# Eight tiles of x loaded at once, and two products between the transposes of stage 12

## The chip, the cores and the metric

The kernel runs on the eight cores of one Trainium2 chip, each with its own 2048 tokens. The time is the device time of the slowest core in microseconds (us). Each core has TensorE (PE, matmuls; PEld are its weight loads), VectorE (DVE), ScalarE (ACT), GpSimd (POOL) and SyncE (SP, which here only starts transfers). Transfers of SP, of ACT and of POOL go through three queues to the same 16 DMA engines.

## The reference

A pre-layernorm layer: attention, then a ternary-weight feed-forward part. Cut to what matters:

```python
x = x + attn(_layernorm(x), Wq, Wk, Wv, Wo)   # 16 heads of 64; blocks of 64 and 16 global keys
x = x + ffn(_layernorm(x), w_gate, w_up, w_down)
# attn: q, k, v = hidden @ W.T; softmax(q k^T / 8 + mask) v; out @ Wo.T      (float32)
# ffn:  down(silu(gate(x)) * up(x)), each a product of activations rounded to
#       8 bits with weights rounded to -1, 0, 1 by the mean of their |w|
```

## The kernel before, in words

x comes in 16 tiles of 128 tokens by 1024 features. Each tile is loaded into one of five buffers `xin`, normalised in place (DVE takes the statistics, L853 to L858; ACT the two functions of the variance, L1251 and L1253; DVE applies them, L869), transposed by eight PE transposes (L445) into two banks `pb`, and copied out by ACT (L1267 to L1277) and DVE (L880 to L892) into `xw`. Tiles 0 to 3 of a half give the blocks A11 and A12; tiles 4 to 7 give A22 and, with DVE, S3 and S1; from these POOL computes S2 and S4 (`x_sums`, L1489 and L1492, two adds for each of these four tiles). The work has two halves of eight tiles.

The projections run in 24 stages g, 12 to each half, in turn V, Q, K. A stage multiplies 1024 tokens with 256 columns by Strassen-Winograd's scheme: seven products s = 0 to 6 of four matmuls each (`prod_mm`, L462; one such float32 matmul of 512 columns is two records in the trace). `ORDER` (L28) gives each product's inputs: product 0 needs only A11, product 2 only A12, product 1 needs S2, which is whole when the last `x_sums` of the half is done. ACT takes bank 0 out after product 0 (`evac`, L1286) before product 2 adds to it. POOL loads each stage's weights (`w_load`, L1463, 1 MB) and computes four sums of them (`w_sums`, L1470 to L1478). In the V stages from the fourth on, the attention of four groups of tokens is spread over the seven slots of the stage: `scores` (L518, L526), a softmax on DVE, ACT and POOL (L1498), `p_transposes` (L545) and `values` (L564), the last of them in slot 6. The result of a group goes out by ACT (L1307) and a POOL transfer (L1503), and ACT waits for the landing of the store before last before it fills that buffer again.

Beside this a stream of 96 weight tiles of the feed-forward part (512 KB each) runs twice through four buffers `tr`: in stages 0 to 11 ACT adds up their absolute values (L1380), in stages 12 to 23 DVE scales and ACT rounds them (L1076, L1389) and SP stores them. `tiles_at(g, s)` says which tile a slot takes: eight to a stage in the first half, and in stage 12 the tiles 96 to 103 in slots 1 to 6. SP loads a tile when ACT is done with the one four before it. All orders are written out by hand, the engines meet by semaphores, and each engine works in order: `pT` counts transposed half tiles, `pP` finished products, `xs_g` the `x_sums`, `x_ld` landed tiles of x.

At the start SP loads tiles 0, 2 and 4 and ACT 1 and 3. Tiles 5, 6 and 7 go into the buffers of 0, 1 and 2, and each waits for the transposes of the tile before it there (L329). POOL loads the weights of stage 0 when tile 1 has landed and those of stage 1 when tile 4 has. DVE takes the statistics of tile j + 1 before it normalises tile j, and PE begins the products 0 and 2 of stage 0 between the transposes of tiles 4 to 7. In stage 12 the tiles 12 to 15 are transposed with one matmul of product 0 behind each.

Of the kernel before, what the change touches and what calls it, by code (L numbers as in the profile page):

```python
# [53 lines left out]
def build_nc():  # L54
# [5 lines left out]
    x_h = din("x", [T, D])  # L60
# [17 lines left out]
    with stack:  # L78
# [111 lines left out]
        x_ld = [sem("x_ld%d" % i) for i in range(5)]  # L190
        w_ld = [sem("w_ld%d" % i) for i in range(2)]
# [130 lines left out]

        with nc.Block() as blk:
# [108 lines left out]
            def _(t):  # L432
                def x_transposes(j):

                    t.wait_ge(xn_d, j + 1)
                    b0 = 4 + 2 * (j % 2)
                    if j == 8:
                        t.wait_ge(kg_d, 4)
                    if j >= 2:
                        prev = j - 2  # L440
                        t.wait_ge(xt_a, acts_of(prev))
                        if decs_of(prev):
                            t.wait_ge(xt_d, decs_of(prev))
                    for c in range(8):
                        mi = t.transpose(  # L445
                            pb[b0 + c // 4][:, (c % 4) * 128:(c % 4 + 1) * 128],
                            xin[j % 5][:, c * 128:(c + 1) * 128], eye)
                        if c % 4 == 3:
                            mi.then_inc(pT, 1)
# [184 lines left out]
                for g in range(NG):  # L634
                    kind, u = "VQK"[g % 3], g // 3
                    for s in range(7):
# [22 lines left out]
                        prod_mm(g, s, 1)  # L659
# [6 lines left out]
                        prod_mm(g, s, 2)  # L666
# [9 lines left out]
                        prod_mm(g, s, 3)  # L676
# [173 lines left out]
            def _(v):  # L850
# [11 lines left out]
                def x_stats(j):  # L862
                    v.wait_ge(x_ld[j % 5], 16 * (j // 5 + 1))
                    stats(j, xin[j % 5]).then_inc(st_d, 1)

                def x_norm(j):

                    v.wait_ge(ln_a, j + 1 + (1 if j >= 8 else 0))
                    v.tensor_scalar(xin[j % 5][:, 0:1024], xin[j % 5][:, 0:1024],  # L869
                                    mv[:, 2 * j:2 * j + 1], rstd[:, j:j + 1],  # L870
                                    ALU.subtract, ALU.mult).then_inc(xn_d, 1)
# [23 lines left out]
                def evac(g, s):  # L895
# [4 lines left out]
                    v.wait_ge(pP, 7 * g + (3 if g == 0 and s == 1 else s + 1))  # L900
# [67 lines left out]
                for g in range(NG):  # L968
                    kind, u = "VQK"[g % 3], g // 3
                    for s in range(7):  # L970
                        if s:
                            evac(g, s - 1)
                        elif g:
                            evac(g - 1, 6)
# [274 lines left out]
            def _(a):  # L1249
# [30 lines left out]
                def evac(g, s):  # L1280
# [6 lines left out]
                    if s == 2:  # L1287
                        a.wait_ge(pP, 7 * g + (3 if g else 2))
# [57 lines left out]
                for g in range(NG):  # L1346
                    kind, u = "VQK"[g % 3], g // 3
                    for s in range(7):
                        if s in (1, 3) and (g or s == 3):
                            evac(g, s - 1)  # L1350
                        if g == 12 and s == 0:
# [3 lines left out]
                            x_evac(13)  # L1355
                            x_evac(14)
# [94 lines left out]
            def _(p_):  # L1451
# [89 lines left out]
                p_.wait_ge(x_ld[1], 16)  # L1541
                w_load(0)
                p_.wait_ge(x_ld[4], 16)
# [172 lines left out]
```

## Time and profile before

| | us |
|---|---|
| median of three runs (lowest, highest) | 1717.52 (1713.22, 1889.51) |
| the profiled execution's own time | 1711.06 |
| its span, slowest core (4) | 1709.5 |
| spans of the eight cores | 1700.5 to 1709.5 |
| PE busy in it | 1637.8, 96% |
| DVE, ACT, POOL busy | 786.6, 539.0, 326.7 |

All rows below are of core 4, the slowest, if they don't say otherwise. A row "A <- B" of the waits says that A sat idle until B had finished. Busy shares are averages over stages of different kinds; the wait of PE in a stage says what bounds that stage.

### The profile page before, as it was taken

The page shows a single profiled execution, that of the slowest core. Times are in us where ns is not written, and L with a number is a line of the kernel's source. Part 1 is how long each engine was busy: PE and PEld are TensorE (multiplying, and loading weights), DVE is VectorE, ACT ScalarE, POOL GpSimd, SP SyncE. Part 2 cuts the span into 40 slices and gives each one's busy share as a digit, 9 for nine tenths or more (in the row PEclk, how much of TensorE's full clock was granted, in tenths as well). Part 3 has the DMA queues.
Part 4 walks back from the last instruction along what each step waited for, and adds up shares of the span by engine and source line. Part 5 has one row for each costly group of instructions (what it writes and reads, how often), then busy time and mean ns, then how long its engine had stood idle before and what let it go on. Part 6 is the DMA issues. An engine that isn't in the chain of part 4 may idle for free.

```text
span 1709.5 us, 24704 instructions; the slowest of 8 cores (1700.5 to 1709.5 us)
## 1 busy us (share of the span) xinstructions
PE 1637.8 (96%) x8290; PEld 792.1 (46%) x8290; DVE 786.6 (46%) x1466; ACT 539.0 (32%) x866; POOL 326.7 (19%) x282
## 2 busy tenths in 40 slices
PE   4999999998999999997999999999999999999996
PEld 3445454544545454543444444444444444444443
DVE  6223232346353444544566664444444444444443
ACT  2434454443444454542111122222222222222221
POOL 3313232324222233325444300000000000000000
PEclk9999999998999999998999999999999999999999
DMA  7666757473887979694434460000000000000000
GB/s 244 198 202 162 216 152 241 132 225 122 204 274 157 280 183 265 185 287 182 123 145 144 148 223 24 26 25 25 26 25 25 25 25 25 25 25 25 26 25 25
DMA packets 64314, 218.01 MB, mean 128 GB/s; under 512 B 7088, under 2 KB 19632, under 8 KB 59072
## 3 DMA queue, kind: packets, MB, share of 16 engines
q1 hardware_dynamic: 54176, 166.75, 32.0%
q0 software_dynamic: 9408, 48.24, 10.0%
q10 hardware_dynamic: 608, 1.45, 0.3%
q8 instruction: 70, 1.15, 0.3%
q14 instruction: 52, 0.43, 0.1%
HBM read 176.57 MB, written 37.75 MB: 125 GB/s over the span
## 4 chain that ended last, share of the span: by engine, by line
PE 82%; DMA 8%; issue 3%; POOL 2%; DVE 2%; ACT 1%; DVEq 1%; SPq 0%; ACTq 0%; POOLq 0%
PE pb L462 27%; PE pb L782 25%; PE pb L804 13%; PE pb L707 10%; DMA tr<-wu 2%; PE pb L564 2%; PE pb L842 2%; DMA wb<-wq 2%; PE pb L545 1%; DMA tr<-wd 1%; DMA xin<-x 1%; DMA ctx_scr<-ct 1%; DMA tr<-wg 1%; PE pb L526 1%; POOL sb L1498 1%
## 5 line engine op out<-in xcount | busy, mean ns | idle before, releaser
L462 PE MATMUL pb<-xw,wb 128*128 128x512 f32 x1344 | 617.3, 602 | 8.9 <-POOL xw L1492 6.7
L462 PEld LDWEIGHTS pb<-xw,wb 128*128 128x128 f32 x1344 | 243.8, 192 | 263.3 <-issue 259.6
L804 PE MATMUL pb<-wd,hqt 128*128 128x512 fp8e4 x1024 | 241.9, 379 | 8.5 <-ACT hqt L1446 7.0
L782 PE MATMUL pb<-wu,aqt 128*128 128x512 fp8e4 x1024 | 243.4, 381 | 2.2 <-DVE sc L1242 2.2
L782 PE MATMUL pb<-wg,aqt 128*128 128x512 fp8e4 x1024 | 242.1, 379 | 2.0 <-ACT sil L1434 1.2
L707 PE MATMUL pb<-wo,cx 128*128 128x512 f32 x448 | 199.5, 597 | 0.3 <-DVE xr L1109 0.3
L1446 ACT COPY hqt<-pb 128x512 bf16<-128x512 bf16 x128 | 74.9, 585 | 375.3 <-PE pb L842 375.3
L804 PEld LDWEIGHTS pb<-wd,hqt 128*128 128x128 bf16 x1024 | 99.5, 98 | 128.6 <-issue 9.8
L782 PEld LDWEIGHTS pb<-wu,aqt 128*128 128x128 bf16 x1024 | 100.4, 98 | 124.0 <-issue 4.2
L1389 ACT ACTIVATE to<-tr,cf 128x1024 fp8e4<-128x1024 f32 x96 | 109.2, 1147 | 117.3 <-DVE tr L1076 117.1
L782 PEld LDWEIGHTS pb<-wg,aqt 128*128 128x128 bf16 x1024 | 95.1, 98 | 94.9 <-issue 3.1
L1434 ACT ACTIVATE sil<-pb,sc 128x512 f32<-128x512 f32 x128 | 87.8, 687 | 154.4 <-PE pb L782 154.3
L707 PEld LDWEIGHTS pb<-wo,cx 128*128 128x128 f32 x448 | 83.1, 191 | 95.5 <-issue 95.1
L1237 DVE SCALAR_TENSOR_TENSOR hhb<-pb,sc,sil 128x512 f32<-128x512 f32 x64 | 47.9, 749 | 140.8 <-PE pb L782 140.8
L1076 DVE TENSOR_SCALAR tr<-tr,sc 128x1024 f32<-128x1024 f32 x96 | 78.0, 821 | 70.5 <-DMA tr<-wu 29.8
L1237 DVE SCALAR_TENSOR_TENSOR hha<-pb,sc,sil 128x512 f32<-128x512 f32 x64 | 47.9, 749 | 134.0 <-PE pb L782 126.2
L1380 ACT ACTIVATE tr<-tr 128x1024 f32<-128x1024 f32 x96 | 100.7, 1051 | 21.1 <-DMA tr<-wg 8.3
L1204 DVE TENSOR_SCALAR hq<-yt 128x512 bf16<-128x512 f32 x128 | 54.7, 427 | 21.4 <-PE pb L842 2.1
L1498 POOL TENSOR_TENSOR sb<-sb,sc 128x640 f32<-128x640 f32 x32 | 43.0, 1344 | 107.3 <-DVE sc L950 106.8
L1251 ACT ACTIVATE sc<-sc 128x1 f32<-128x1 f32 (+1 forms) x33 | 6.7, 203 | 179.8 <-DVE sc L858 179.8
L921 DVE TENSOR_TENSOR vt<-pb,u 128x512 f32<-128x512 f32 x24 | 16.6, 692 | 90.0 <-PE pb L462 90.0
L1470 POOL TENSOR_TENSOR wb<-wb 128x512 f32<-128x512 f32 x24 | 30.6, 1274 | 142.1 <-DMA wb<-wk 77.7
(134 smaller groups left out, 1429.8 us busy)
## 6 DMA issues: line engine op xcount, KB each, us to landing
tr<-wg SPq DMA_DIRECT2D x64, 512.0 KB, 6.0
tr<-wu SPq DMA_DIRECT2D x64, 512.0 KB, 6.7
tr<-wd SPq DMA_DIRECT2D x64, 512.0 KB, 5.5
wb<-wv POOLq DMA_DIRECT2D x8, 1024.0 KB, 8.2
wb<-wq POOLq DMA_DIRECT2D x8, 1024.0 KB, 8.3
wb<-wk POOLq DMA_DIRECT2D x8, 1024.0 KB, 14.4
ctx_scr<-ct POOLq DMA_DIRECT2D x32, 256.0 KB, 5.8
cx<-ctx_scr POOLq DMA_DIRECT2D x8, 1024.0 KB, 10.6
```

What stands on the lines that cost most here:

```text
L462: mi = t.matmul(pb[BANK[bank]][:, 0:512], wt_[:, off:off + 128], xw[:, a_slot * 2048 + kc * 512: a_slot * 2048 + (kc + 1) * 512], start=fi ...
L707: mi = t.matmul(pb[BANK[bank]][:, 0:512], cx[i % 2][:, off:off + 128], wo7[:, w0:w0 + 512], start=(kc == 0 and s in (0, 1, 3, 4)), stop=(k ...
L782: mi = t.matmul(pb[bank][:, 0:512], aqt[:, kc * 2048 + c * 128: kc * 2048 + (c + 1) * 128], wt_[n // 2][:, kc * 1024 + (n % 2) * 512: kc * ...
L804: mi = t.matmul(pb[4 + half][:, 0:512], hqt[j % 3][:, q * 128:(q + 1) * 128], wd[kc // 8][:, (kc % 8) * 1024 + half * 512: (kc % 8) * 1024 ...
L1076: v.tensor_scalar(tr[i % 4][:, 0:1024], tr[i % 4][:, 0:1024], mw[:, 3 + k:4 + k], CMAG, ALU.mult, ALU.add).then_inc(tn_d, 1)
L1204: v.tensor_single_scalar(hq[n % 4][:, 0:512], yt[n % 2][:, 0:512], -CMAG, ALU.add).then_inc(hq_d, 1)
L1237: v.scalar_tensor_tensor(hsl, pb[2 + n % 2][:, 0:512], sgu[:, 2 * c + 1:2 * c + 2], sil[j % 3][:, 0:512], ALU.mult, ALU.mult)
L1380: a.activation(buf, buf, AF.Abs, accum_out=absac[:, i:i + 1]).then_inc(tn_a, 1)
L1389: a.activation(to[i % 4][:, 0:1024], buf, AF.Sign, bias=negc, saturate=False).then_inc(tn_a, 1)
L1434: a.activation(sil[j % 3][:, 0:512], pb[n % 2][:, 0:512], AF.Silu, scale=sgu[:, 2 * c:2 * c + 1]).then_inc(si_a, 1)
L1446: a.copy(hqt[k % 3][:, 0:512], pbh[6 + n % 2][:, 0:512]).then_inc(ht_a, 1)
L1498: p_.tensor_tensor(ap, ap, sc_bcast(221 + 8 * (q % 2), 8), ALU.mult).then_inc(nm_g, 1)
```

## The change

The tiles 5, 6 and 7 go into `tr0`, `tr1` and `tr2`, with semaphores of their own (`x5_ld`), and are loaded without a wait right behind tile 4. The first three weight tiles, which used to be loaded into these buffers early, now wait for the transposes of tiles 5, 6 and 7. The loads of tiles 8 to 12 stay behind them in SP's order, and none of these waits for more than that any more, as their buffers hold tiles 0 to 4. POOL loads stage 0's weights when tile 4 has landed and stage 1's when tile 7 has.

In stage 12, slot 0 now has the products 0 and 2, two matmuls behind the transposes of each tile, and `prod_waits` comes behind the first transposes. Product 1 stays in slot 1, the products 3 to 6 move up to slots 2 to 5, and slot 6 has only the attention's part. The evacuations on ACT and DVE move along.

```diff
             def _(e):
                 def x_load(j):
-                    if j >= 5:
-                        e.wait_ge(pT, 2 * (j - 5) + 2)
+                    if 5 <= j < 8:
+                        e.dma_start(tr[j - 5][:, 0:1024],
+                                    x_h.ap()[j * 128:(j + 1) * 128, :]
+                                    ).then_inc(x5_ld[j - 5], 16)
+                        return
+                    if j >= 8:
+                        last = j - 5 if j >= 13 or j < 10 else j - 10
+                        e.wait_ge(pT, 2 * last + 2)
...
                 def tern_load(i):
                     if i >= 4:
                         e.wait_ge(tn_a, i - 3)
+                    elif i < 3:
+                        e.wait_ge(pT, 2 * (5 + i) + 2)
...
                         if g == 12 and s == 0:
-                            prod_waits(g, s)
                             for kc in range(4):
                                 x_transposes(12 + kc)
-                                prod_mm(g, s, kc)
+                                if kc == 0:
+                                    prod_waits(g, 0)
+                                if kc == 2:
+                                    prod_waits(g, 2)
+                                prod_mm(g, kc // 2 * 2, 2 * (kc % 2))
+                                prod_mm(g, kc // 2 * 2, 2 * (kc % 2) + 1)
...
-                        prod_waits(g, s)
-                        prod_mm(g, s, 0)
+                        ps = s if g != 12 or s == 1 else s + 1 if s < 6 else None
+                        if ps is not None:
+                            prod_waits(g, ps)
+                        if ps is not None:
+                            prod_mm(g, ps, 0)
...
@@ DVE, one slot earlier in stage 12 @@
-                        if s:
+                        if g == 12:
+                            if s >= 2:
+                                evac(g, s if s > 2 else 1)
+                        elif s:
                             evac(g, s - 1)
...
@@ ACT @@
                             x_evac(13)
+                            evac(g, 0)
                             x_evac(14)
...
@@ POOL @@
-                p_.wait_ge(x_ld[1], 16)
+                p_.wait_ge(x_ld[4], 16)
                 w_load(0)
-                p_.wait_ge(x_ld[4], 16)
+                p_.wait_ge(x5_ld[2], 16)
                 w_load(1)
```

SP at the start of the program, before (`xin_57` to `xin_61` are the five buffers, `tr_62` to `tr_65` the four):

```order
L330 DMA xin_61<-x 128x1024
L330 DMA xin_57<-x 128x1024 [waits pT]
L330 DMA xin_58<-x 128x1024 [waits pT]
L330 DMA xin_59<-x 128x1024 [waits pT]
L337 DMA tr_62<-wg 128x1024
L337 DMA tr_63<-wg 128x1024
L337 DMA tr_64<-wg 128x1024
L330 DMA xin_60<-x 128x1024 [waits pT]
L330 DMA xin_61<-x 128x1024 [waits pT]
```

and with the change:

```order
L341 DMA xin_61<-x 128x1024
L334 DMA tr_62<-x 128x1024
L334 DMA tr_63<-x 128x1024
L334 DMA tr_64<-x 128x1024
L350 DMA tr_62<-wg 128x1024 [waits pT]
L350 DMA tr_63<-wg 128x1024 [waits pT]
L350 DMA tr_64<-wg 128x1024 [waits pT]
L341 DMA xin_60<-x 128x1024 [waits pT]
L341 DMA xin_61<-x 128x1024 [waits pT]
```

The wait has moved from the three tiles of x to the three weight tiles behind them. PE where stage 12 begins (`pb4` to `pb7` take the transposes, `pb0` the products), before:

```order
L445 MATMUL pb5<-cf_43,xin2_59 128x128 x4
L462 MATMUL pb0<-xw_50,wb0_51 128x512
L445 MATMUL pb6<-cf_43,xin3_60 128x128 x4
L445 MATMUL pb7<-cf_43,xin3_60 128x128 x4
L462 MATMUL pb0<-xw_50,wb0_51 128x512
L445 MATMUL pb4<-cf_43,xin4_61 128x128 x4
```

and with the change:

```order
L458 MATMUL pb5<-cf_43,xin2_59 128x128 x4
L475 MATMUL pb0<-xw_50,wb0_51 128x512 x2
L458 MATMUL pb6<-cf_43,xin3_60 128x128 x4
L458 MATMUL pb7<-cf_43,xin3_60 128x128 x4
L475 MATMUL pb0<-xw_50,wb0_51 128x512 x2
L458 MATMUL pb4<-cf_43,xin4_61 128x128 x4
```

Each tile's transposes have two matmuls behind them in place of one. PE at the end of stage 12 (`pb6` takes the transposes of the last group, `pb7` its values, `pb3` the last product, `wb1_52` is stage 13), before:

```order
L545 MATMUL pb6<-cf_43,sb0_70 80x128 x4
L462 MATMUL pb2<-xw_50,wb0_51 128x512
L462 MATMUL pb3<-xw_50,wb0_51 128x512 x2
L564 MATMUL pb7<-pts10_75,vp_55 64x64 x8
L564 MATMUL pb7<-pts11_76,vp_55 64x64 x8
L462 MATMUL pb3<-xw_50,wb0_51 128x512 x2
L462 MATMUL pb0<-xw_50,wb1_52 128x512 x4
```

and with the change:

```order
L558 MATMUL pb6<-cf_43,sb0_70 80x128 x4
L475 MATMUL pb3<-xw_50,wb0_51 128x512
L577 MATMUL pb7<-pts10_75,vp_55 64x64 x8
L577 MATMUL pb7<-pts11_76,vp_55 64x64 x8
L475 MATMUL pb0<-xw_50,wb1_52 128x512 x4
```

Between the last transposes and the last values stands one matmul in place of three.

## Rows read from the trace of the kernel before

**Rows 1.** Spans of the cores: us and mean granted clock, the slowest and the fastest.

```profile
core 4: 1709.5 us, clock 0.990
core 5: 1700.5 us, clock 0.989
```

**Rows 2.** Table by stretch: busy us (count) of each engine, granted clock, DMA share, GB/s.

```profile
12.00:15.00 3.00, 0.86 (x4) 0.89 (x5) 2.85 (x7) 0.41 (x2) 1.23 (x2) 1.00 0.50 135
...
50.70:395.50 344.80, 344.76 (x1796) 167.19 (x1794) 111.92 (x210) 149.51 (x284) 88.97 (x84) 1.00 0.66 193
398.90:402.30 3.40, 3.40 (x12) 2.26 (x12) 2.08 (x5) 0.89 (x3) 0.13 (x1) 0.52 1.01 357
412.50:419.40 6.90, 5.95 (x39) 3.00 (x40) 0.21 (x2) 0.00 (x0) 6.73 (x6) 0.51 0.01 2
```

**Rows 3.** PE's waits, 0 to 60 us and 355 to 430: us, times, longest.

```profile
PE pb L462 <- POOL xw L1492: 4.4, 1, 4.4
...
PE pb L445 <- ACT xw L1267: 3.1, 1, 3.1
PE pb L462 <- POOL xw L1492: 2.4, 1, 2.4
```

**Rows 4.** In order of time, 0 to 60 us: start, us, what, x records [idle before].

```profile
11.98 0.70 POOL L1463 DMA_DIRECT2D wb<-wv  x1 [11.28 <-DMA xin<-x]
14.29 0.55 POOL L1463 DMA_DIRECT2D wb<-wq  x1 [1.61 <-DMA xin<-x]
19.62 1.27 POOL L1470 TENSOR_TENSOR wb<-wb 128x512 f32<-128x512 f32 x1 [4.78 <-DMA wb<-wv]
26.68 0.69 DVE L853 BATCH_NORM_STATS2 sc<-xin 128x6 f32<-128x512 f32 x1 [5.25 <-DMA xin<-x]
33.53 1.27 POOL L1489 TENSOR_TENSOR xw<-xw 128x512 f32<-128x512 f32 x1 [8.53 <-DVE xw L892]
38.16 1.66 POOL L1489 TENSOR_TENSOR xw<-xw 128x512 f32<-128x512 f32 x1 [1.95 <-DVE xw L892]
46.87 8.80 PE L462 MATMUL pb<-xw,wb 128*128 128x512 f32 x16 [4.36 <-POOL xw L1492]
47.98 1.05 ACT L1380 ACTIVATE tr<-tr 128x1024 f32<-128x1024 f32 x1
```

**Rows 5.** DMA issues at 12, 14.3 and 16.1 us: count, size, us to landing.

```profile
wb<-wv POOLq DMA_DIRECT2D x1, 1024.0 KB, 7.5
...
wb<-wq POOLq DMA_DIRECT2D x1, 1024.0 KB, 11.6
...
xin<-x SPq DMA_DIRECT2D x1, 512.0 KB, 10.4
```

**Rows 6.** DMA queues, 18 to 20 us: packets, MB, share (q0 POOL's, q1 SP's).

```profile
q0 software_dynamic: 78, 0.52, 76.5%
...
q1 hardware_dynamic: 1, 0.00, 2.9%
```

**Rows 7.** In order of time, around the start of stage 12.

```profile
402.17 1.58 POOL L1489 TENSOR_TENSOR xw<-xw 128x512 f32<-128x512 f32 x1 [5.49 <-DVE xw L892]
411.83 1.26 POOL L1492 TENSOR_TENSOR xw<-xw 128x512 f32<-128x512 f32 x1
```

**Rows 8.** In order of time, around the start of stage 13.

```profile
446.37 0.58 ACT L1307 COPY ct<-pb 128x512 f32<-128x512 f32 x1 [5.38 <-DMA ctx_scr<-ct]
447.69 1.15 PE L564 MATMUL pb<-pts,vp 80*64 80x64 f32 x32 [1.41 <-ACT pts L1300]
467.83 1.28 DVE L1076 TENSOR_SCALAR tr<-tr,sc 128x1024 f32<-128x1024 f32 x1 [4.54 <-DMA tr<-wg]
469.85 10.54 PE L462 MATMUL pb<-xw,wb 128*128 128x512 f32 x24 [0.17 <-DVE u L910]
```

**Rows 9.** ACT in order of time, stage 1.

```profile
72.27 0.58 ACT L1286 COPY e<-pb 128x512 f32<-128x512 f32 x1 [11.16 <-PE pb L462]
```

**Rows 10.** Chain that ended last, towards the end of stage 23: start, us, what.

```profile
758.93 20.30 DMA tr<-wd
```

More of the change, by code:

```diff
@@ L190, in build_nc @@
         x_ld = [sem("x_ld%d" % i) for i in range(5)]
+        x5_ld = [sem("x5_ld%d" % i) for i in range(3)]
         w_ld = [sem("w_ld%d" % i) for i in range(2)]
@@ L321, in tern_dst, with xbuf @@
             return td_scr.ap()[:, kc * 1024:(kc + 1) * 1024]
+        def xbuf(j):
+            return tr[j - 5] if 5 <= j < 8 else xin[j % 5]
         with nc.Block() as blk:
@@ L446, in x_transposes @@
                             pb[b0 + c // 4][:, (c % 4) * 128:(c % 4 + 1) * 128],
-                            xin[j % 5][:, c * 128:(c + 1) * 128], eye)
+                            xbuf(j)[:, c * 128:(c + 1) * 128], eye)
                         if c % 4 == 3:
@@ L654, in _ @@
                         q0 = 4 * (u - 1)
-                        prod_waits(g, s)
-                        prod_mm(g, s, 0)
+                        ps = s if g != 12 or s == 1 else s + 1 if s < 6 else None
[3 more added lines that the diff above has]
+                            prod_mm(g, ps, 0)
                         if att and 2 <= s <= 5:
                             p_transposes(q0 + s - 2, 0)
-                        prod_mm(g, s, 1)
+                        if ps is not None:
+                            prod_mm(g, ps, 1)
                         if att and s < 4:
@@ L665, in _ @@
                             v_transposes(u, s - 1)
-                        prod_mm(g, s, 2)
+                        if ps is not None:
+                            prod_mm(g, ps, 2)
                         if att and 2 <= s <= 5:
@@ L675, in _ @@
                             x_transposes(5 + s)
-                        prod_mm(g, s, 3)
+                        if ps is not None:
+                            prod_mm(g, ps, 3)
                         if kind == "K" and s == 0 and u < 4:
@@ L862, in x_stats @@
                 def x_stats(j):
-                    v.wait_ge(x_ld[j % 5], 16 * (j // 5 + 1))
-                    stats(j, xin[j % 5]).then_inc(st_d, 1)
+                    if 5 <= j < 8:
+                        v.wait_ge(x5_ld[j - 5], 16)
+                    else:
+                        v.wait_ge(x_ld[j % 5], 16 * (1 if j < 5 else (j + 2) // 5))
+                    stats(j, xbuf(j)).then_inc(st_d, 1)
                 def x_norm(j):
                     v.wait_ge(ln_a, j + 1 + (1 if j >= 8 else 0))
-                    v.tensor_scalar(xin[j % 5][:, 0:1024], xin[j % 5][:, 0:1024],
+                    v.tensor_scalar(xbuf(j)[:, 0:1024], xbuf(j)[:, 0:1024],
                                     mv[:, 2 * j:2 * j + 1], rstd[:, j:j + 1],
@@ L899, in evac @@
                         return
-                    v.wait_ge(pP, 7 * g + (3 if g == 0 and s == 1 else s + 1))
+                    v.wait_ge(pP, 7 * g + (3 if g % 12 == 0 and s == 1 else s + 1))
                     if s == 1:
@@ L970, in _ @@
                     for s in range(7):
-                        if s:
+                        if g == 12:
+                            if s >= 2:
+                                evac(g, s if s > 2 else 1)
+                        elif s:
                             evac(g, s - 1)
-                        elif g:
+                        if g not in (0, 13) and s == 0:
                             evac(g - 1, 6)
@@ L1287, in evac @@
                     if s == 2:
-                        a.wait_ge(pP, 7 * g + (3 if g else 2))
+                        a.wait_ge(pP, 7 * g + (3 if g % 12 else 2))
                         if kind == "V" and g:
@@ L1348, in _ @@
                     for s in range(7):
-                        if s in (1, 3) and (g or s == 3):
+                        if g == 12:
+                            if s == 1:
+                                evac(g, 2)
+                        elif s in (1, 3) and (g or s == 3):
                             evac(g, s - 1)
```

## The prediction

> **What bounds the kernel now.** I read the spans first: the slowest core is 9 us above the fastest [rows 1], so what counts is what core 4 and its like do. Its time is 1711.06 us for a span of 1709.5; the median of the runs shown, 1717.52, stands 6.5 us above that execution. Next the table by stretch: from 50.7 to 395.5 us PE is busy for 344.76 of 344.80 us at the full clock [rows 2]. So between the two places that the change touches PE is the bound, and it must inherit whole what the first place gives, as long as nothing else comes too late. PE's waits name the two places. In the first 60 us it sits idle 4.4 us at product 1 of stage 0, until POOL's last sum; at stage 12 it sits idle 3.1 us until ACT has the last A11, and 2.4 us until POOL's last sum again [rows 3]. Both are ends of one chain, load of x, normalise, transpose, copy out, two POOL adds a tile. I followed it backwards in order of time.
>
> **The start.** DVE began the statistics of tile 5 at 26.68, after 5.25 us of idle time until the tile landed [rows 4]; without that wait they begin at 21.4: that load could not start before tile 0's transposes, at 16.1, and then took 10.4 us [rows 5]. The change takes this wait away, if the tile lands by 21.4. The loads of tiles 0 to 4 were in at about 14.25 (POOL issues wq at 14.29 on that landing [rows 4]). Behind tile 4 SP's queue now goes on with tiles 5 to 7 at once. The weights of stage 0 are issued at 14.3 in place of 11.98, and the first of their data took over two us to flow, so SP's queue has the DMA engines nearly alone until about 16.5, enough for tile 5 and half of tile 6 (0.79 MB in 2.2 us at 357 GB/s, which the engines reached in a busy stretch [rows 2]). Tile 5 is thus in by about 16 and costs nothing.
>
> For the rest it matters how the queues share. Between 18 and 20 us, tile 5's load being two us old, POOL's queue moved 78 packets and SP's one [rows 6]. I read that as: weights in flight hold back tiles of x. Then wv lands 7.5 us after its issue, as before [rows 5], at 21.8; tile 6 by 23; tile 7 by about 24.3. DVE needs tile 6 at about 23.8 and tile 7 at about 27.6, estimated from its pace of some 2.5 us a tile, and more once it also copies transposes out. So DVE never waits, and the whole chain of tiles 4 to 7 comes 5.3 to 5.6 us earlier: S1 of tile 4 (33.53 before) at 28.0, S1 of tile 5, for which POOL waited until 38.16 [rows 4], at 32.7.
>
> Now POOL. It issues wq only when tile 7 has landed, and wq stands ahead of the stage 0 sums in its order: sums from 24.9 to 30.3 (four of 1.27 us with what lies between them, 5.4 us). They used to be done at 25.0 (19.62 + 5.4), 8.5 us before the first x sum at 33.53 [rows 4]. That first x sum could now start at 28.0, and starts at 30.3; its pair ends at 33.0, and the second pair, ready at 32.7, loses 0.3 to 0.5. From 38.16 to the start of product 1 at 46.87 it was 8.7 us of POOL adds; 33.1 + 8.7 = 41.8. **The start gives 46.87 - 41.8 = 5.1 us**, bounds 5.5 (tile 7 in early) and 1.2 (below). The Trainium skill, "DMA: Bandwidth & Descriptors", section "Queues, rings and completion order", says that each DMA engine takes turns between the queues that have work, a packet at a time; by that rule tiles 6 and 7 would share with wv, be in by 21, and the start would give 5.4. The rows are against an even turn, and the difference is 0.3 us.
>
> What goes late in exchange: the first three weight tiles. They are now issued with the three transposes, at about 29.6, 32.6 and 35.2 by the shifted chain, and used from about 39 (some 3.5 us ahead of the fourth, which was used at 47.98 [rows 4]); they are in time if the third lands in about 5 us. Tiles 8 to 12 (2.6 MB, 7.3 us at 357 GB/s [rows 2]) then go out in one block and the fourth weight tile stands behind them: issued at 37.5, landed at about 47.8, where ACT now wants it at 42.5. ACT waits 5 us. Behind it in ACT's order are four or five more weight tiles and then the copy that PE needs, L1286 of stage 1, at 72.27 before after 11.16 us of idle time [rows 9]. That idle time is the cover: it takes the 5 us and leaves 6. Cost nothing. Half way through stage 1 the stream is as far as before, and as the DMA engines are busy for only 0.66 of the time to 395.5 [rows 2], the 5.1 us stay.
>
> **Stage 12.** Waiting for A11 behind tile 12's transposes in place of ahead of them lets these run 3.1 us earlier [rows 3], on the heels of stage 11. ACT's A11 copy ends when it did, at about 398. ACT then finds tile 12 ready, and DVE's S1 of tile 12, which released POOL before, is bound by DVE's own work ahead of it and comes some 1.5 us earlier. POOL starts at 400.6 in place of 402.17 and has eight adds in a row, to 413.09 before [rows 7], 10.9 us. Do the added matmuls hold it up? A product matmul is 0.86 us at full clock (24 records in 10.54 us, two to a matmul [rows 8]), a tile's transposes 0.9. From 398.2 on PE does matmuls and transposes of 2.6 us a tile, POOL 2.65: tile 15 is transposed at 406, POOL gets to it at 408.6. No. So product 1 begins at 411.8 in place of 413.45, 1.6 us, with four matmuls (3.4 us) already done: **PE is 5.1 us ahead there.**
>
> Then it is held back twice. At slot 6 the last `values` waited 1.41 us for ACT, who had waited 5.38 us for a store to land [rows 8]. ACT and the store are tied to the slots, that is they come 1.6 us earlier and no more, while PE now has one matmul ahead of it and not three: it gets there 3.4 us earlier, waits 3.2 us, and leaves slot 6 with 3.4 us of its 5.1 left. And in stage 13 at slot 5 PE waits for L910, which stands behind a weight tile that DVE waits 4.54 us for [rows 8]. DVE was done 0.17 us after PE had come there. This stream is also only 1.6 us earlier, so PE waits again and keeps 1.6 + 0.2 = **1.8 us from stage 12**. Bounds: 5.0 if the stream also catches up (3.4 and the 1.6 below), 0.1 if the clock falls at slot 6. The clock: after the 3.1 us of idle time PE ran 3.4 us at half speed, and after the waits at 408 to 413 it ran 5.95 us so [rows 2], 3 us lost. The gap is now 2.9 us in place of 4.7 (with the small matmul in it), so about half of that may go, the 1.6; I count none, as the new 3.2 us at slot 6 can cost 1.7, half of the 3.4 us that followed the 3.1 of idle time. The Trainium skill, "TensorE: Matmul & The Clock Gate", section "Why this matters for your kernels", warns of idle gaps between bursts of matmuls because the array falls back to half rate; by that rule the gap at slot 6 costs 1.7 us and stage 12 gives 0.1.
>
> From there on every stage is driven by PE's counts or by ACT's, all are earlier by the same time, and so is the wait at the end of stage 23 where a weight tile took 20.3 us to land [rows 10]. Sum: 5.1 + 1.8 = 6.9 us; 1711.06 - 6.9 = 1704.2 for such an execution, and 1717.5 - 6.9 = **1710.6** against the median. Two per cent, about what a measurement of this kernel can tell from no change, is 34 us.
>
> **Rivals.** *PE keeps it all* (the wait for L910 was only 0.17 us long, so DVE may have more room than one execution shows): 5.1 + 5.0 = 10.1 us, 1707.4. Against it is that the slowest core sets the time. *The weights come late.* wv now competes with tiles 5 to 7. If it takes 11.6 us as wq did [rows 5], it lands at 25.9, the sums end at 31.3, the first x pair at 34.0, 1.3 us behind, and product 1 of stage 0 with it; if SP's queue holds it back for as long as POOL's held back tile 5, some 4 us in all, it lands at 29, and 1.2 us of the 5.5 stay. Together with the clock falling at slot 6 (0.1 for stage 12) the total is 1.3 to 4.2: 1713.3 to 1716.2. *Slower*: the block of tiles 8 to 12 chokes the weight stream at the start. If its loads took 20.3 us each, as at the end of stage 23 [rows 10], the fourth would land at 57.8, the eighth, which waits for ACT to be done with it, at 79.3 and the ninth at about 82; L1286 of stage 1 comes behind the ninth, at 83. Before, it came at 72.27 [rows 9] and PE used it one product later, at about 76: 7 us lost, 1.8 of it given back by stage 12, 1722.7. It decides from the point at which L1286 comes later than 78. The DMA engines' share of 0.66 from there on [rows 2] speaks against it. *The change does nothing at the start* (1717.5 - 1.8 = 1715.7), since DMA bandwidth is the true bound there: all tiles of x, both weights and the weight tiles are the same bytes; but the engines were half idle from 12 to 15 us [rows 2], and tiles 8 to 12 are not needed before stage 10.
>
> **How the numbers follow.** Forecast 0.50, PE keeps it all 0.20, late weights or nothing at the start 0.22, slower 0.06, outside all this 0.02. The runs of one kernel scatter by 2 to 4 us around their median, and the middle case has 1.8 us of unknown clock to each side: 1702 to 1720 holds the first three cases with that scatter. All cases lie within 2% of 1717.5: within 0.96, faster 0.02, slower 0.02 for what I haven't thought of.
>
> **What would show it.** DVE's wait for xin at L853 gone at tile 5; S2's last sum 5 us earlier; product 1 of stage 0 near 41.8. POOL's first x sum right behind the last weight sum. ACT idle about 5 us for the fourth weight tile, and still idle ahead of L1286 in stage 1. In stage 12 PE's first transposes without a wait, product 1 about 6.7 us earlier than 413.45 on core 4, a wait of 3 us at the last `values`, and a new wait of 1.5 to 2 us for L910 in stage 13. It is wrong if tiles 6 or 7 come late for DVE, if wv lands after 24, or if stage 13 has no wait.

## The result, and the profile after

| | us |
|---|---|
| before, median of 22 runs (lowest, highest) | 1715.49 (1709.93, 1900.32) |
| changed, median of 22 runs (lowest, highest) | 1710.52 (1705.12, 1901.59) |
| ratio, 95% interval | 0.9972 (0.9962 to 0.9982) |
| that is | 4.8 us less (3.1 to 6.5) |
| profiled execution: own time, span of the slowest core (0) | 1708.48, 1706.9 |

In some executions the cores of a die, or two of them, show a lower granted clock and longer spans (on the chip of `e6_slot1_free` to `e9_light_change` cores 4 to 7 in all of them, at 0.93 or less), so the ratios leave such executions out, and the mean spans below are taken over those dies alone whose four cores were all above 0.985, with the standard error over these dies.

The forecast was 1710.6 us and 6.9 us less. The time came out, the difference is two thirds of the forecast, and the sum behind it is right in some terms only. I go through the profile in the order of the prediction; if nothing else is said, it is of core 4, as the rows of before are.

The spans first (us, mean granted clock):

```profile
core 0: 1706.9 us, clock 0.992
...
core 4: 1704.1 us, clock 0.989
```

Core 4 is 5.4 us shorter than in [rows 1], while core 0, at 1702.2 before, is 4.7 us longer. One core of one execution isn't enough to judge a change of 5 us; below I use means over the eight cores too.

**The start**, in order of time: start, us, engine, line, what, records, and in brackets the idle time ahead and what ended it.

```profile
14.77 0.70 POOL L1496 DMA_DIRECT2D wb<-wv  x1 [14.07 <-DMA xin<-x]
...
20.36 1.01 POOL L1496 DMA_DIRECT2D wb<-wq  x1 [4.88 <-DMA tr<-x]
20.43 0.81 DVE L895 TENSOR_SCALAR xin<-xin,sc 128x1024 f32<-128x1024 f32 x1
21.16 0.69 DVE L876 BATCH_NORM_STATS2 sc<-tr 128x6 f32<-128x512 f32 x1
...
23.16 1.26 POOL L1503 TENSOR_TENSOR wb<-wb 128x512 f32<-128x512 f32 x1 [1.80 <-DMA wb<-wv]
23.33 1.64 DVE L895 TENSOR_SCALAR xin<-xin,sc 128x1024 f32<-128x1024 f32 x1 [0.38 <-issue]
24.57 1.53 POOL L1506 TENSOR_TENSOR wb<-wb 128x512 f32<-128x512 f32 x1
...
26.64 1.23 DVE L895 TENSOR_SCALAR tr<-tr,sc 128x1024 f32<-128x1024 f32 x1
...
27.29 1.73 POOL L1511 TENSOR_TENSOR wb<-wb 128x512 f32<-128x512 f32 x1
...
29.27 1.27 POOL L1522 TENSOR_TENSOR xw<-xw 128x512 f32<-128x512 f32 x1 [0.26 <-DVE xw L918]
...
42.61 2.04 PE L475 MATMUL pb<-xw,wb 128*128 128x512 f32 x2 [4.36 <-POOL xw L1525]
```

The statistics of tile 5 begin at 21.16 without a wait, in place of 26.68 after 5.25 us [rows 4]. Tile 7 is in at 20.3, since POOL issues wq on it, and wv lands at 23.1, 8.3 us after its issue. But the two normalisations (L895) of tiles 4 and 5 last 1.64 and 1.23 us, in place of 0.81 as the row at 20.43 does: at that very time POOL adds up the weights of stage 0, and its own adds are stretched too, to 1.53 and 1.73. So the first x sum, 33.53 before, comes at 29.27, and product 1 of stage 0 at 42.61, in place of 46.87 [rows 4]. POOL waited for DVE there (0.26 us); its own weight sums were done.

The queues from 15 to 18 us (q1 is SP's, q0 POOL's: packets, MB, share):

```profile
q1 hardware_dynamic: 249, 0.88, 88.0%
...
q0 software_dynamic: 1, 0.01, 1.6%
```

wv was issued at 14.77, and to 18 us its queue moved one packet. By then most of tiles 5 to 7 was through.

ACT in the first stages, in order of time:

```profile
43.68 1.06 ACT L1413 ACTIVATE tr<-tr 128x1024 f32<-128x1024 f32 x1 [1.36 <-DMA tr<-wg]
54.02 1.06 ACT L1413 ACTIVATE tr<-tr 128x1024 f32<-128x1024 f32 x1 [8.71 <-DMA tr<-wg]
...
69.23 0.58 ACT L1315 COPY e<-pb 128x512 f32<-128x512 f32 x1 [3.45 <-PE pb L475]
```

The third weight tile is 1.36 us late for ACT and the fourth 8.7. Nobody feels it: at the copy of stage 1 that PE needs, ACT still has 3.45 us to spare, of the 11.16 in [rows 9]. From the table by stretch (busy us and count of PE, PEld, DVE, ACT, POOL, then the granted clock, DMA share, GB/s):

```profile
50.70:355.00 304.30, 304.30 (x1663) 147.81 (x1662) 90.22 (x171) 134.72 (x249) 81.47 (x78) 1.00 0.72 195
...
409.00:413.60 4.60, 4.45 (x39) 2.16 (x39) 1.03 (x2) 0.45 (x1) 3.06 (x3) 0.64 0.02 4
444.00:448.00 4.00, 4.00 (x12) 1.69 (x9) 0.75 (x1) 3.65 (x4) 1.87 (x3) 0.57 1.03 119
```

PE is busy without a gap to 355 us. What is lost on core 4 between the two places is clock: PE alone, by stretch behind product 1 (busy us, granted clock, DMA share, GB/s),

```profile
46.00:48.00 2.00, 2.00 (x4) 0.50 1.01 336
48.00:50.00 2.00, 2.00 (x6) 0.88 0.97 299
```

it stays at the lower level (1.2 GHz) until 48.5, some 6 us from the start of product 1, behind its 4.36 us of idle time. Before, PE was at full clock again some 4 us after that start. That takes 1.2 of core 4's 4.26 us; on the mean of the cores the way from product 1 of stage 0 to the end of stage 11 is equally long (348.6 and 349.0 us).

**Stage 12.** PE in order of time, then its waits from 385 to 500 us (us in total, times, longest):

```profile
392.68 1.06 PE L458 MATMUL pb<-cf,xin 128*128 128x128 f32 x8 [0.26 <-ACT xw L1296]
...
409.15 2.63 PE L475 MATMUL pb<-xw,wb 128*128 128x512 f32 x4 [0.34 <-POOL xw L1525]
```

```profile
PE pb L577 <- ACT pts L1329: 3.2, 1, 3.2
...
PE pb L475 <- ACT xw L1296: 1.4, 1, 1.4
PE pb L558 <- ACT pts L1329: 0.9, 1, 0.9
```

Of the 3.1 us ahead of tile 12's transposes 0.3 are left and 1.4 have come behind them; the 2.4 for POOL at product 1 [rows 3] are 0.3. POOL's block of adds:

```profile
397.89 1.58 POOL L1522 TENSOR_TENSOR xw<-xw 128x512 f32<-128x512 f32 x1 [4.24 <-DVE xw L918]
...
407.53 1.26 POOL L1525 TENSOR_TENSOR xw<-xw 128x512 f32<-128x512 f32 x1
```

It lasts 10.9 us, as in [rows 7], so the added matmuls don't hold it up. Then the forecast's new wait is there: 3.2 us at the last `values` (L577), for ACT (in order of time)

```profile
441.73 0.58 ACT L1336 COPY ct<-pb 128x512 f32<-128x512 f32 x1 [5.43 <-DMA ctx_scr<-ct]
```

which waits for a store, as in [rows 8]. In 444 to 448, right behind it, the granted clock is 0.57. But on cores 1, 5 and 7 there is no wait at the last `values`. They wait in stage 13 instead, 1.9 to 3.3 us for DVE's sum `u` (L936, L910 before), here core 1's (the same view, 385 to 480 us):

```profile
PE pb L475 <- DVE u L936: 3.3, 1, 3.3
```

The mean over the eight cores of one execution of each kernel, us:

| | before | after | earlier by |
|---|---|---|---|
| product 1 of stage 0 | 45.7 | 42.0 | 3.6 |
| end of stage 11 | 394.3 | 391.0 | 3.3 |
| product 1 of stage 12 | 412.1 | 407.8 | 4.3 |
| end of stage 13's transposes of v, ahead of the wait for `u` | 465.6 | 459.8 | 5.7 |
| first scores of block 28 (stage 23's end) | 778.3 | 775.2 | 3.1 |
| span | 1705.0 | 1701.7 | 3.4 |

So 5.7 us are gained by stage 13, and over two of them are gone again before the attention ends. Core 0 shows it most: 3.0 us early at stage 13, 5.2 us late at block 28. PE's waits from 470 to 790 us on core 0, before:

```profile
PE pb L518 <- DVE kt L921: 9.0, 1, 9.0
PE pb L545 <- POOL sb L1498: 3.9, 3, 2.6
```

and after:

```profile
PE pb L531 <- DVE kt L947: 11.3, 1, 11.3
PE pb L558 <- POOL sb L1531: 6.5, 3, 3.4
PE pb L475 <- DVE u L936: 1.6, 2, 1.0
PE pb L577 <- ACT pts L1329: 0.8, 1, 0.8
```

12.9 us have become 20.2. The long one is at the scores of block 28, and DVE, for which it waits, waits itself for two weight tiles (DVE in order of time, after, core 4):

```profile
768.51 0.75 DVE L1105 TENSOR_SCALAR tr<-tr,sc 128x1024 f32<-128x1024 f32 x1 [7.04 <-DMA tr<-wd]
774.05 0.75 DVE L1105 TENSOR_SCALAR tr<-tr,sc 128x1024 f32<-128x1024 f32 x1 [4.78 <-DMA tr<-wd]
```

### The profile page after: what moved, and what is told of

Read it like the earlier page. It is cut to its first block, busy times and chain, and to the rows that moved or that the text cites. A ratio compares the mean times of both kernels' runs of the same rounds, so it can differ in the third digit from the quotient of the medians.

```text
span 1706.9 us, 24704 instructions; the slowest of 8 cores (1695.0 to 1706.9 us)
## 1 busy us (share of the span) xinstructions
PE 1637.0 (96%) x8290; PEld 791.3 (46%) x8290; DVE 790.6 (46%) x1466; ACT 539.1 (32%) x866; POOL 329.6 (19%) x282
## 4 chain that ended last, share of the span: by engine, by line
PE 83%; DMA 7%; DVE 3%; issue 2%; POOL 2%; ACT 1%; DVEq 1%; SPq 0%; ACTq 0%; POOLq 0%
PE pb L475 27%; PE pb L805 25%; PE pb L827 13%; PE pb L730 11%; DMA tr<-wu 2%; PE pb L577 2%; DMA wb<-wq 2%; PE pb L865 2%; DMA tr<-wd 1%; PE pb L558 1%; DMA ctx_scr<-ct 1%; DMA tr<-wg 1%; PE pb L539 1%; DVEq L878 1%; POOL xw L1522 1%
## 5 line engine op out<-in xcount | busy, mean ns | idle before, releaser
L1233 DVE TENSOR_SCALAR hq<-yt 128x512 bf16<-128x512 f32 x128 | 54.6, 427 | 21.4 <-PE pb L865 2.1
```

The lines of the kernel that those rows point to most:

```text
L1233: v.tensor_single_scalar(hq[n % 4][:, 0:512], yt[n % 2][:, 0:512], -CMAG, ALU.add).then_inc(hq_d, 1)
```

## Experiments

Three questions came out of this. Which part of the change gave what? Did POOL's weight sums slow DVE down at the start? And is it the weight stream that took back what PE had gained?

Beside the ratios of the slowest core I use the mean span of the cores; that doesn't hang on which core happens to be slowest.

**One part alone.** `e1_front` has the change of the loads and buffers, and stage 12 as before. Against the changed kernel, cut:

```diff
                         if g == 12 and s == 0:
+                            prod_waits(g, s)
                             for kc in range(4):
                                 x_transposes(12 + kc)
-                                if kc == 0:
-                                    prod_waits(g, 0)
...
+                                prod_mm(g, s, kc)
```

> The change at the start alone, stage 12 as before. Theory (the two parts add): product 1 of stage 0 begins 3.6 us earlier than before in the mean of the cores, as in the changed kernel, and the whole is 3.5 us faster (3 to 4.5). Rival (the weight stream of stages 13 to 23 eats what comes early, whichever part brings it): 0 to 2 us faster, with PE's idle time from 460 to 790 us longer by the rest.

`e2_stage12` has stage 12's new order on the kernel before; the loads wait as they did. Against the changed kernel, cut:

```diff
-                    if 5 <= j < 8:
-                        e.dma_start(tr[j - 5][:, 0:1024],
...
+                    if j >= 5:
+                        e.wait_ge(pT, 2 * (j - 5) + 2)
```

> The change in stage 12 alone, the start as before. Theory: the first v transposes' end in stage 13 is 1.5 to 2 us earlier relative to stage 12's first transposes' place, so 1.3 us faster in the whole (0.5 to 2). Rival (the last values' bare wait and the clock that falls behind it cost what the four early matmuls give): no change or up to 1 us slower.

`e3_change` is the changed kernel itself on the same chip (no edit).

> The changed kernel itself, on the chip of the two halves. Theory: 4.8 us faster than before, the sum of the two halves within 1.5 us. Rival (the stream is the limit): clearly less than their sum.

| same chip | median | ratio (95%) | mean span (dies) | against before |
|---|---|---|---|---|
| before | 1713.98 | | 1705.9 ± 0.3 (64) | |
| `e1_front` | 1711.38 | 0.9984 (0.9972 to 0.9997) | 1703.5 ± 0.4 (20) | -2.4 |
| `e2_stage12` | 1713.83 | 0.9998 (0.9982 to 1.0014) | 1704.6 ± 0.7 (21) | -1.3 |
| `e3_change` | 1712.56 | 0.9995 (0.9975 to 1.0015) | 1702.2 ± 0.6 (21) | -3.7 |

By the slowest core, only the start's part is told from nothing. By the mean span the two parts, 2.4 and 1.3, add up to the 3.7 of the whole, but the 1.3 of stage 12 is less than twice its error and could be nothing. `e1_front` lies between its theory (3.5) and its rival (0 to 2). The repeat of the changed kernel does not show a gain by its ratio (-4.3 to +2.6 us); its interval overlaps that of the first comparison, whose -4.8 is the better measured number. In the first comparison the changed kernel has a mean span of 1701.7 ± 0.4 (37 dies), some 4 us below the kernel before on the two chips where that one's cores are on record (1705.9 and 1705.5). The steps inside say more. `e1_front` has product 1 of stage 0 at 41.6 on the mean of the cores, 4.1 us early, and ends 2.4 us early: the start too loses part of its gain on the way. Stage 12's order gives more alone than behind an early start: from the end of stage 11 to the end of stage 13's transposes the cores need 71.3 us before, 67.0 in `e2_stage12`, but 68.8 in the change and 68.1 in `e3_change` (means of the eight cores of one execution). And from the end of stage 11 to product 1 of stage 12 it is 17.8 us in both kernels with the old order, and 16.8 in all that have the new one (`e2_stage12`, `e3_change`, `e4_split_sums` and the change, to 0.05 us). The wait in stage 13 is in the waits of `e1_front` as well (core 1):

```profile
PE pb L458 <- ACT xw L1283: 3.0, 1, 3.0
...
PE pb L475 <- DVE u L926: 2.3, 1, 2.3
```

It needs no new order in stage 12, then. Four cores of the kernel before have it too (0.2 to 3.4 us), and seven of `e1_front` (0.9 to 2.6).

**POOL against DVE at the start.** `e4_split_sums` is the changed kernel with only two of the four weight sums ahead of the x sums; `e13_sums_last` has all four behind them:

```diff
-                w_sums(0)
+                w_sums(0, 0)          # first two (e13_sums_last: not here)
                 for j in range(4, 8):
                     x_sums(j)
+                w_sums(0, 1)          # the other two (e13_sums_last: all four)
```

> The changed kernel with the last two of stage 0's four weight sums put behind the eight x sums on POOL (products 4 and 6 need them, not product 1). Theory (POOL's weight sums run against DVE's normalising of tiles 4 and 5 and slow it: 1.64 and 1.23 us in place of 0.81): one of the two long ones goes or shrinks, S1 of tile 4 comes 0.4 to 0.8 us earlier, product 1 of stage 0 with it, and the whole is 0.5 us faster than the changed kernel. Rival (DVE is late for another reason, ACT's or the landing of the tiles): no change.

> The changed kernel with all four weight sums of stage 0 behind the eight x sums, so that POOL does nothing while DVE normalises tiles 4 and 5. Theory (POOL's adds against DVE's tensor_scalar): both take 0.81 us on all cores, and S1 of tile 4 ends 6.6 us after the statistics of tile 5 begin, as before, in place of 7.75. Product 1 of stage 0, which needs two of the sums, starts about 1.5 us later than in the changed kernel. Rival (DVE late for ACT or a landing): 7.75 us stays.

`e4_split_sums`: 1713.93, ratio 0.9989 (0.9973 to 1.0006), mean span 1702.8 ± 0.6, no better than the change (1702.2 ± 0.6). `e13_sums_last` is read for its first 45 us alone. In order of time, core 4 of `e4_split_sums`:

```profile
21.97 1.26 POOL L1512 TENSOR_TENSOR wb<-wb 128x512 f32<-128x512 f32 x1 [2.63 <-DMA wb<-wv]
22.69 1.08 DVE L895 TENSOR_SCALAR xin<-xin,sc 128x1024 f32<-128x1024 f32 x1 [0.37 <-issue]
23.37 1.53 POOL L1515 TENSOR_TENSOR wb<-wb 128x512 f32<-128x512 f32 x1
...
25.45 0.81 DVE L895 TENSOR_SCALAR tr<-tr,sc 128x1024 f32<-128x1024 f32 x1
```

and of `e13_sums_last`:

```profile
22.36 0.81 DVE L895 TENSOR_SCALAR xin<-xin,sc 128x1024 f32<-128x1024 f32 x1 [0.39 <-issue]
24.84 0.81 DVE L895 TENSOR_SCALAR tr<-tr,sc 128x1024 f32<-128x1024 f32 x1
...
43.11 7.18 PE L475 MATMUL pb<-xw,wb 128*128 128x512 f32 x12 [7.08 <-POOL wb L1515]
```

Mean of the eight cores, us:

| | normalise tile 4 | normalise tile 5 | statistics of tile 5 to S1 of tile 4 | product 1 |
|---|---|---|---|---|
| before | 0.81 | 0.81 | 6.6 | 45.7 |
| change | 1.46 | 1.26 | 7.75 | 42.0 |
| `e3_change` | 1.53 | 1.24 | 7.8 | 41.9 |
| `e4_split_sums` | 1.26 | 0.81 | 7.1 | 41.5 |
| `e13_sums_last` | 0.81 | 0.81 | 6.7 | 43.6 |

Where a weight sum runs beside a normalisation, that one is long; where none does, it is 0.81 on every core. This is shown, then: the weight sums cost the start's chain 1.1 us. Before, they ran from 19.6 to 25 [rows 4], on core 4 in DVE's idle 5.25 us, where they met nothing; on core 0 they stretched the normalisations of tiles 2 and 3 to 1.43 and 1.24 us, ahead of the same wait, which hid it. The wait that the change removes was also their cover. The Trainium skill, "SBUF — State Buffer", section "Who interferes with whom", says that `tensor_scalar` can run in a mode that needs the ports which DVE shares with GpSimd, and that the one that starts first keeps them for its whole instruction; the trace agrees, with 0.81 becoming 1.64 and POOL's 1.27 becoming 1.73 where they overlap. `e13_sums_last` also shows why they can't simply go behind: product 1 needs two of them and waits 7.1 us. Splitting them gives 0.4 to 0.5 us at product 1, too little to be measured in the time.

**Slot 1 and the last values.** Two attempts to keep what is lost at the last `values`. `e6_slot1_free` leaves slot 1 of stage 12 without a product and has product 1 in slot 2, 3 to 6 in the slots of before; `e7_values_later` has the last `values` behind the second matmul of stage 13:

```diff
-                        ps = s if g != 12 or s == 1 else s + 1 if s < 6 else None
+                        ps = s if g != 12 or s > 2 else {1: None, 2: 1}[s]     # e6
...
-                        if att and s >= 3:
+                        if att and s >= 3 and (g, s) != (12, 6):               # e7
                             values(q0 + s - 3)
+                        if g == 13 and s == 0:
+                            values(15)
```

> The changed kernel with the empty slot of stage 12 moved from slot 6 to slot 1: product 1 in slot 2 and products 3 to 6 in their old slots. Theory (product 1 waits for POOL but the attention of slot 1 does not, and the last values need cover): the scores of group 13 start about 3 us earlier, PE's wait at the last values is under 1.5 us and the clock stays up behind it, and the transposes of stage 13 end 1.5 to 3 us earlier than in the changed kernel. Rival (POOL, with normalising behind its weight sums, makes PE wait in slot 3): the same end of stage 13's transposes.

> The changed kernel with the last values of stage 12 moved behind the second matmul of stage 13. Theory (their bare wait of 2.3 to 3.2 us and the half clock behind it cost what they take): the wait shrinks by 1.7 us, stage 13's transposes end 1.7 to 3 us earlier. Rival (the stream holds stage 13's product 5 back anyway): the wait moves to the vector engine's second sum (u4) in stage 13 and nothing is won.

There is no ratio for these: the medians are 1821.89 and 1823.43 against 1828.42 for the kernel before. What can be read are the waits of cores 0 to 3. PE's, 385 to 480 us, core 0 of `e6_slot1_free`:

```profile
PE pb L558 <- ACT pts L1329: 2.3, 1, 2.3
PE pb L475 <- ACT xw L1296: 1.4, 1, 1.4
```

and of `e7_values_later`:

```profile
PE pb L577 <- ACT pts L1331: 2.3, 1, 2.3
```

The first takes the wait away on cores 0 and 1, which get one of 2.3 and 3.0 us for the same engine, ACT, at L558, an earlier place; cores 2 and 3 wait at both. The second still waits at the `values` on cores 0 and 3 (2.3 and 1.3 us), and cores 1 to 3 wait 4.2 to 4.3 us for `u` in stage 13, which is what its rival said: the wait moves. From tile 12's transposes to the end of stage 13's transposes the four cores need 66.8 to 71.4 us (`e6_slot1_free`) and 65.7 to 71.2 (`e7_values_later`), and the eight of the change 65.9 to 70.6. Neither met its theory, and a gain in the time isn't shown.

`e12_slot1_split` joins the edits of `e6_slot1_free` and `e4_split_sums`, on a third chip.

> The changed kernel with the empty slot of stage 12 moved to slot 1 and the last two weight sums of stage 0 behind the x sums. Theory (both give a little: 0.4 us at the start, 1 to 2 us in stage 12): 6 to 8 us faster than before. Rival (the stream takes it back): 3 to 5 us, as the change itself.

1722.48 against 1735.27 (medians of all executions); ratio 0.9978 (0.9961 to 0.9995), 3.8 us less, and a mean span of 1700.7 ± 0.7 against 1705.5 ± 0.5. That is the rival's 3 to 5 us and not the 6 to 8 of the theory: as good as the change and not to be told from it. PE still waits at block 28 for 5.0 to 10.3 us there.

**The weight stream.** If the stream's landings take back what PE gains, a gain must stay whole when the stream is light. `e8_light_before` and `e9_light_change` are the kernel before and the changed one with weight tiles of 256 columns in the second pass in place of 1024, and a constant for the scale that DVE multiplies with. All instructions stay, 96 loads are a quarter as large; both compute with other rounded weights.

```diff
-                    e.dma_start(tr[i % 4][:, 0:1024],
-                                tern_src(i % 96)).then_inc(t_ld[i % 4], 16)
+                    n = 1024 if i < 96 else 256
+                    e.dma_start(tr[i % 4][:, 0:n],
+                                tern_src(i % 96)[:, 0:n]).then_inc(t_ld[i % 4], 16)
...
-                                                mw[:, 3 + k:4 + k], CMAG,
+                                                0.5, CMAG,
```

> The kernel before, with the second pass of the weight stream (tiles 96 to 191) loading a quarter of each tile's columns and DVE scaling by a constant, so the rounded weights and the output are other ones. It is the base for the run below. Theory (the 15 us that PE sits idle between 470 and 790 us come from landings of that stream): most of it goes, 8 to 14 us faster than before. Rival (POOL's chain and the program's order make it): under 4 us faster.

> The changed kernel with the same quarter loads in the second pass. Theory (the heavy stream gives back part of what the change brings): against the light kernel before, this one is faster by the whole of what stands at the end of the transposes of stage 13, 5.5 to 6.5 us, where the heavy pair differs by 1 to 5. Rival (the difference of the heavy pair is scatter of executions and nothing is given back): the light pair differs by as much as the heavy pair, 1 to 5 us.

1811.94 and 1807.74, 4.2 us between the medians; cores 0 to 3 of the profiled executions have mean spans of 1695.6 and 1690.9, 4.7 us apart. `e10_light_before` and `e11_light_change` are the same two kernels on the third chip:

> The kernel before with quarter loads in the second pass of the weight stream (output is another one), once more, on a chip without a lasting slow die if there is one. Theory: PE's idle time from 470 to 795 us falls from about 15 to 5 us on every core, and the whole is 9 to 16 us faster than before. Rival (POOL and program order set it): under 4 us.

> The changed kernel with the same quarter loads, once more. Theory (the heavy stream gives back what comes early): 5 to 6.5 us faster than the light kernel before, and the stretch from stage 13's transposes to the last scores within 0.7 us of the light kernel before's. Rival: 1 to 4 us faster, with the stretch longer by 2 us or more as with the full loads.

`e10_light_before` is 0.9908 (0.9883 to 0.9933) of the kernel before. `e11_light_change` has no ratio. The mean spans are 1691.2 ± 0.3 (8 dies) and 1684.8 ± 0.3 (6 dies): **6.4 ± 0.5 us apart**. Six cores of each profiled execution were above 0.985; their mean:

| | light before | light change | earlier by |
|---|---|---|---|
| product 1 of stage 0 | 45.5 | 41.8 | 3.7 |
| end of stage 13's transposes | 464.0 | 457.0 | 6.9 |
| first scores of block 28 | 764.0 | 757.0 | 7.0 |
| span | 1690.5 | 1684.1 | 6.4 |

PE's waits on core 6 from 455 to 790 us, `e10_light_before`,

```profile
PE pb L519 <- DVE kt L922: 4.0, 1, 4.0
PE pb L546 <- POOL sb L1499: 1.3, 1, 1.3
```

and `e11_light_change`:

```profile
PE pb L532 <- DVE kt L948: 4.6, 1, 4.6
PE pb L476 <- DVE u L937: 0.4, 1, 0.4
```

From stage 13 to block 28 both take 300.0 us, and the twelve cores lie within 299.5 to 301.6. With the full stream it is 310 to 315 before and 310 to 322 after, 312.7 and 315.4 on the mean. So the loads of the second pass cost some 13 us in these stages, they make the cores differ, and they take back about 2.7 us from a PE that comes earlier.

Could the constant, and not the loads, have made DVE faster? The rows of DVE's scaling say no. Core 6, 455 to 790 us, `before` and then `e10_light_before`: busy us, mean ns, idle time ahead and what ended it.

```profile
L1076 DVE TENSOR_SCALAR tr<-tr,sc 128x1024 f32<-128x1024 f32 x86 | 71.6, 841 | 69.1 <-DMA tr<-wu 28.9 <-DMA tr<-wd 25.3 <-DMA tr<-wg 14.9
L1077 DVE TENSOR_SCALAR tr<-tr 128x1024 f32<-128x1024 f32 x86 | 72.3, 861 | 12.9 <-DMA tr<-wd 5.3 <-DMA tr<-wu 5.0 <-DMA tr<-wg 2.7
```

One scaling takes about as long in both (841 and 861 ns); what falls is the wait for landings, from 69.1 to 12.9 us.

The light pair also says what holds PE back in stages 12 and 13. In `e11_light_change` none of the six cores waits at the last `values`, and at `u` none waits more than 0.4 us, for ACT's store lands sooner (core 6; 5.28 us with the full loads):

```profile
437.75 0.59 ACT L1337 COPY ct<-pb 128x512 f32<-128x512 f32 x1 [2.04 <-DMA ctx_scr<-ct]
```

How much is taken back is not a fixed number. The same stretch, mean of the eight cores of one execution each, is 312.4 us in `e2_stage12`, where PE is not early at the start, but 315.4 in `e1_front`, 318.2 in `e4_split_sums` and 320.7 in `e3_change`, the changed kernel in one of its slower executions. By mean spans, which rest on more executions, it is the 6.4 of the light pair less the 4.2 and 3.7 of the full one: 2 to 3 us.

## Why the prediction was right, and where it was not

- **The wait for tile 5 goes.** Right: 21.16, forecast 21.4.
- **"Weights in flight hold back tiles of x."** Wrong. By this reading of [rows 6] tile 7 lands at 24.3; it landed at 20.3. Two microseconds in which one queue moved next to nothing don't show who has precedence. What decided was a step that the forecast had, too small: wv's data took over three us to begin to flow on core 4, not two, and from 15 to 18 us SP's queue moved 249 packets against one. The Trainium skill, "DMA: Bandwidth & Descriptors", section "Queues, rings and completion order", lets each DMA engine take turns between the queues, a packet at a time. The trace of the kernel before agrees where all three have work: from 22 to 23 us they moved 17, 18 and 17 packets. Tile 7 doesn't test it, as its queue and wv's hardly met; that it came near the 21 of the rule is luck. As the tiles were in time by either reading, this cost nothing.
- **"The start gives 5.1 us."** Mis-sized: 4.26 on core 4 and 3.6 on the mean. Two things are missing in this term. The sums of the weights, put at 5.4 us of POOL's own time, cost DVE 1.1 us, because they no longer lie in its idle time. The forecast let them end last, at 30.3; in the run DVE's S1 came last, held up by them, and released POOL at 29.27. And the wait of 5.25 us was core 4's: over the cores, the statistics of tile 5 began between 24.0 and 26.7, so the faster ones had less to gain.
- **ACT and the weight tiles, "cost nothing".** Right in the end, not in size: the fourth tile was 8.7 us late, forecast 5, and left 3.45 us of cover at the copy of stage 1, forecast 6.
- **"From 50 to 395 us PE must inherit whole what the start gives."** Right on the mean (3.6 and 3.3). On core 4, 1.2 us went to a longer stretch at 1.2 GHz behind product 1, which I had taken as fixed.
- **Product 1 of stage 12 comes 1.6 us earlier by stage 12's order.** Mis-sized: 1.0 in every comparison of means (17.8 to 16.8 us from the end of stage 11), as DVE's S1 of tile 12 came 1.0 us earlier, not 1.5. On core 4 product 1 came 4.3 us earlier than 413.45, forecast 6.7. POOL's block of 10.9 us is right.
- **The clock in stage 12, counted as none.** The lower clock ahead of product 1 is gone and that behind it is shorter, as the 0.64 of 409 to 413.6 against the 0.51 of [rows 2] shows. In exchange the wait at the last `values` is followed by 3.4 us at 1.2 GHz, as feared. The Trainium skill, "TensorE: Matmul & The Clock Gate", section "Why this matters for your kernels", warns of such gaps; the trace agrees here, with 0.57 in 444 to 448.
- **3.2 us at the last `values`.** Right on core 4 (3.17), 2.3 to 3.0 us on four others, absent on three.
- **A wait for L910 in stage 13 of 1.5 to 2 us.** Half right: 1.8 to 3.3 on four cores and none on the other four, core 4 among them; only core 0 has both. It was not new either: four cores had it before. Up to the transposes of stage 13, ahead of this wait, stages 12 and 13 gave 2.1 us more on the mean, forecast 1.8.
- **"From there on every stage is driven by PE's counts or by ACT's, all are earlier by the same time."** Wrong, and the largest miss: about 2.7 of the 5.7 us gained were given back from stage 13 to block 28, some 0.6 of it at stage 13's own waits. The loads of the weight tiles do it, as the light pair shows; that these don't land earlier when they are asked for earlier is my reading of it. The row was there: 20.3 us for one tile [rows 10], behind the longest wait of PE in the attention. With the light stream the gain stays whole.

So the time is met in part by luck. The median of 1717.52 that it started from was 2 us above the one of 22 runs, and that hides the 2.1 us by which the difference missed. The 6.4 of the light pair is near 6.9, but its parts are others: 3.7 at the start, forecast 5.1, and 3.2 in stages 12 and 13, forecast 1.8, which had counted the two waits that the light stream takes away. Of the rivals, "PE keeps it all" is excluded, "the weights come late" came near in size (1.3 to 4.2 us less) with the wrong cause, and "slower" and "nothing at the start" did not happen.

What stays open: why a core's stream holds it back more in one execution than in another (core 0's stretch to block 28 was 310.4 us before, 318.6 after and 328.4 in `e3_change`), and why with the full loads the store ahead of the last `values` is late on some cores only. No run here tells what in the memory or the queues sets that.

## What to carry to other kernels

Before you count an idle time as gain, look at what runs on the other engines in it: work that was free in the gap of an engine may slow that engine down once it is busy there. A gain early in a kernel reaches the end only if every later wait is tied to the engine that gained; a stream of loads that lands at its own pace takes the gain back, and one experiment with smaller loads tells how much. For a change of a few tenths of a per cent, compare means over all cores and executions, as the slowest core of one execution can go the other way.

## What the runs showed of the hardware

- A DVE `TENSOR_SCALAR` of 128x1024 float32 lasts 0.81 us alone and up to 1.9 beside POOL's `TENSOR_TENSOR` of 128x512, which goes from 1.27 to 1.5 to 1.7; DVE's statistics of 0.68 us don't change beside them.
- Behind the start's wait of 3 to 4.4 us PE was at full clock again 3.3 to 5.9 us after the start of product 1, from core to core of one execution (granted clocks of 0.70 to 0.95 in 43 to 52 us).
- Three tiles of 512 KB queued behind five others land 5.6 us after those (14.8 to 20.3). 1 MB of weights, issued by POOL at 14.77, moved one packet up to 18 us and landed at 23.1.
- Half of the weight stream's loads cut to a quarter (96 tiles, 512 to 128 KB) shorten the kernel by 0.9%, although TensorE is busy for 96% of it.
